# Four decoder sequences on one core: the order of steps planned anew, the key-tile fills made steps, the first loads in another order

### Which function is being tuned?

```python
x = _layernorm(x + _L0_attn_ref(x, ...))               # causal linear attention, 16 heads of 8, q and k through elu + 1
x = _layernorm(x + _L0_xattn_ref(x, ctx_1024, ...))    # softmax attention over the 154 context rows
x = _layernorm(x + _L0_ffn_ref(x, ...))                # x @ sign(w).T * scale + bias, clipped
x = _layernorm(x + _L1_attn_ref(x, ...))               # full softmax self-attention, 512 x 512 per head
x = _layernorm(x + _L1_xattn_ref(x, ctx_1024, ...))    # softmax attention over the context
x = _layernorm(x + _L1_ffn_ref(x, ...))                # ifft(fft(x) @ w) + bias, here one 128 x 128 matrix
```

### What was edited?

The simulated transfers share one channel: each begins when the channel is free, takes its bytes (768 KB for q or k) over 205 GB/s, and is seen 1.5 us later. `rank` now weighs the remaining way to the end (WAY 0.6) and puts sequences one behind the other by 25 each; LEAD, SLACK, START and FIRST have new values. The fills of the key tiles become steps "keys" in ScalarE's order, with a broadcast column of w_lin as the operand that is scaled by zero. The constant table is loaded without the Fourier tables first, then w_lin, and the contexts' loads move from ScalarE's queue to the end of SyncE's.

```diff
-        "cos": np.cos(k),
-        "sin": np.sin(k),
-        "nsin": -np.sin(k),
         "state0": in_group & (r[:, None] // QUAD % 2 == 0),
         "state1": in_group & (r[:, None] // QUAD % 2 == 1),
         "head": (r[:, None] % QUAD // DH == np.arange(J)[None, :]),
         "ones": (r[:, None] == MAX_ROWS + np.arange(TILE)[None, :]),
         "tailmask": (r[:, None] % TAIL >= P - TAIL_AT),
         "eps": EPS_DEN * (r[:, None] % HALF == DH),
+        "cos": np.cos(k),
+        "sin": np.sin(k),
+        "nsin": -np.sin(k),
...
+    if kind == "keys":
+        return [("act", 1.95)]
...
-        return [("pe", .9), ("act", .6), ("dve", .65), ("put", 1.05), ("get", 1.4)]
+        return [("pe", .9), ("act", .6), ("dve", .65), ("put", 1.85), ("get", 1.65)]
     if kind == "kx":
-        return [("pe", .3), ("act", .3), ("dve", .3), ("put", 1.05), ("get", 1.4)]
+        return [("pe", .3), ("act", .3), ("dve", .3), ("put", 1.85), ("get", 1.65)]
...
-        return [("pe", .46), ("act", .5), ("put", .36), ("get", .7)]
+        return [("pe", .46), ("act", .5), ("put", .45), ("get", .6)]
...
-SETTLE = {"pe": .25, "act": .17, "dve": .14, "pool": .12, "sp": .1, "put": 2.4, "get": 2.6}
+KBYTES = {"q": 768, "k": 768, "kx": 231, "shift": 16}
+GBPS = 205.
+LATENCY = 1.5
+SETTLE = {"pe": .25, "act": .17, "dve": .14, "pool": .12, "sp": .1, "put": 5., "get": 5.}
...
+        if kind == "xscores" and step[4] == 2:
+            return [(("prep", "ffn0"), 0), (("prep", "ffn1"), 2)]
...
+    preps += [("keys", c, e) for c in range(CONTEXTS) for e in range(TILE)]
...
-        t = end[x, n - 1] if n else FIRST.get(x, FIRST.get(x[0], 0.) if x[0] == "prep" or x[2:] in ((LIN,), (X0,)) else 0.)
+        t = end[x, n - 1] if n else FIRST.get(x, FIRST.get(x[0::2], FIRST.get(x[0], 0.)))
...
+        if x[0] in ("k", "kx") and n == 4:
+            for e in range(TILE):
+                key = "keys", out.context[x[1], block_of(x[2])], e
+                if (key, 0) not in end:
+                    return None
+                t = max(t, end[key, 0])
...
-        return LEAD.get((x[0], n), LEAD.get(x[0], 0.)) - (PREP_LATE if x[0] == "prep" else STAGGER * x[1]) + \
+        return LEAD.get((x[0], n), LEAD.get(x[0], 0.)) - (PREP_LATE if x[0] in ("prep", "keys") else STAGGER * x[1]) + \
             WAY * length(x, n)
...
-        end[x, n] = begin + dur + SETTLE[kind]
+        if kind in ("put", "get"):
+            dma_free = max(dma_free, begin + .35) + KBYTES[x[0]] * 1.024 / GBPS
+            end[x, n] = dma_free + LATENCY
+        else:
+            end[x, n] = begin + dur + SETTLE[kind]
...
-WAY = 0
-STAGGER = 0
+WAY = 0.6
+STAGGER = 25
 IDLE = 100.
 PREP_LATE = 0.
 WIDE_LATE = 0.
-START = {"pe": 8., "act": 6., "dve": 8., "pool": 6., "sp": 9.}
-FIRST = {"xt": 11., "kx": 14., "prep": 26.}
-SLACK = {"pe": 0.1, "dve": 0.35, "act": 0.35}
-LEAD = {"max": 50, "shift": 180, "scores": -20, "xscores": -20, "lin_scores": 30, "values": 100, "xvalues": 10,
-        "lin_values": -80, "norm": 10, "turn": -20, "y": 70, "ln": -120, "xt": -20, "q": 20, "k": 60, "v": 20,
-        "kx": 110, "vx": 40, "bias": -40, "state": 120, "planes": -50, "ktok": -100}
+START = {"pe": 5., "act": 5., "dve": 5., "pool": 26., "sp": 15.}
+FIRST = {("xt", 0, LIN): 5.5, ("xt", 1, LIN): 7., ("xt", 2, LIN): 8.5, ("xt", 3, LIN): 10., ("k", LIN): 8.5,
+         ("q", LIN): 8.5, ("v", LIN): 8.5, "prep": 26., "keys": 25.}
+SLACK = {"pe": 0.1, "dve": 0.1, "act": 0.15}
+LEAD = {"shift": 40, "scores": -30, "xscores": -10, "lin_scores": -20, "values": -40, "xvalues": 160,
+        "lin_values": 80, "norm": 10, "turn": 170, "y": 60, "ln": -170, "k": 200, "v": 50, "kx": -40, "vx": -120,
+        "bias": -50, "state": 80, "planes": 50, "ktok": 30}
...
-            sp.dma_start(C[:, :], const[:, 0:CONST_AT["later"][0]]).then_inc(tables_in, 16)
+            n = CONST_AT["cos"][0]
+            sp.dma_start(C[:, 0:n], const[:, 0:n]).then_inc(tables_in, 16)
+            sp.dma_start(WL[:, :], w_lin).then_inc(lin_in, 16)
             sp.dma_start(LATER, const[:, CONST_AT["later"][0]:CONST_AT["later"][1]]).then_inc(mask_in, 16)
-            sp.dma_start(WL[:, :], w_lin).then_inc(lin_in, 16)
...
+            sp.dma_start(C[:, n:], const[:, n:CONST_AT["later"][0]]).then_inc(weights_in, 16)
+            for s in range(B):
+                sp.dma_start(CT[s][:, :], ctxT[s]).then_inc(ctx_in[s], 16)
...
-                        sp.wait_ge(keys_set, TILE * (c + 1))
+                        for e in range(TILE):
+                            sp.wait_ge(*passed(("keys", c, e), 0))
...
-                act.dma_start(CT[s][:, :], ctxT[s]).then_inc(ctx_in[s], 16)
             act.wait_ge(tables_in, 16)
-            for c in range(CONTEXTS):
-                for e in range(TILE):
-                    nc.scalar.activation(KM[c][:, :, e, :], over(C[:, 0:T if WIDE[c] else S], NG), ACT.Identity,
-                                         bias=table["ones"][:, e:e + 1], scale=0.0).then_inc(keys_set, 1)
             for step, n in ORDER["act"]:
                 kind, s, layer = step[:3]
                 bank = BANK[PLAN.bank_of[step]] if step in PLAN.bank_of else None
+                if kind == "keys":
+                    _, c, e = step
+                    act.wait_ge(lin_in, 16)
+                    nc.scalar.activation(KM[c][:, :, e, :], over(WIDE_ROW, NG), ACT.Identity,
+                                         bias=table["ones"][:, e:e + 1], scale=0.0).then_inc(sems["keyed"], 1)
```

More of the change, by code:

```diff
@@ L231, in needs @@
     kind, s = step[:2]
-    if kind == "prep":
+    if kind in ("prep", "keys"):
         return []
@@ L367, in plan @@
     turned, planes = [], []
+    dma_free = 0.
     left = {}
@@ L554, in signal @@
             return "probs"
+        if kind == "keys":
+            return "keyed"
         if kind in ("q", "k", "kx"):
@@ L684, in build @@
         cleared = sem("cleared")
-        keys_set = sem("keys_set")
         stored = sem("stored")
@@ L759, in split_parts @@
             return room[:, 0:S], room[:, S:2 * S]
-        NW = 24
+        NW = 25
         FIRST_USED = sorted(range(CONTEXTS), key=lambda c: [c != PLAN.context[s, 0] for s in range(B)], reverse=False)
         N_ZERO = 3
+        first = WL[:, 0:1]
+        WIDE_ROW = bass.AP(tensor=first.tensor, offset=first.offset, ap=[list(first.ap[0]), [0, T]])
         N_TABLES = 1
```

### What did one profiled run look like?

The page is one execution under the profiler, slowest core; times in us unless marked ns, Lnnn a source line. Parts: engine busy times, 40 slices in busy tenths (PEclk is TensorE's granted clock), DMA queues, the critical chain, the costliest instruction groups (busy, mean ns, idle before and its releaser), DMA issues.

```text
span 727.5 us, 10995 instructions
## 1 busy us (share of the span) xinstructions
PE 632.3 (87%) x4130; PEld 349.3 (48%) x4130; DVE 379.0 (52%) x929; ACT 376.2 (52%) x555; POOL 82.9 (11%) x150
## 2 busy tenths in 40 slices
PE   1899989898999589995999669999599989997981
PEld 1577666454775234552445435445344445443531
DVE  0521336363444269862777347876298457423612
ACT  6534535535148510554645736547455756674462
POOL 6300100001002200002000300001200100000122
PEclk9999989889599975998999969999899999998995
DMA  7000221313000730006000550002400160031000
GB/s 191 1 2 3 67 48 31 88 29 91 1 5 7 199 82 2 3 13 165 1 2 3 149 138 4 3 1 77 114 27 3 46 158 4 4 84 30 5 25 19
DMA packets 30147, 34.96 MB, mean 48 GB/s; under 512 B 4368, under 2 KB 17296, under 8 KB 30096
## 3 DMA queue, kind: packets, MB, share of 16 engines
q1 hardware_dynamic: 27408, 32.90, 17.6%
q10 hardware_dynamic: 2688, 1.36, 0.6%
HBM read 18.34 MB, written 15.92 MB: 47 GB/s over the span
## 4 chain that ended last, share of the span: by engine, by line
PE 77%; DMA 7%; ACT 5%; DVE 4%; issue 3%; SPq 3%; ACTq 1%; POOL 0%; POOLq 0%
PE BANK L1254 12%; PE BANK L1256 8%; PE OTP L1309 8%; PE SC L1276 7%; PE SC L1219 5%; DMA QS<-QD 4%; PE OTP L1324 4%; PE SC L1290 4%; PE SC L1294 4%; PE OTP L1321 4%; PE BANK L1346 3%; PE OTP L1238 3%; PE SC L1214 3%; DMA QD<-OT 2%; PE BANK L1158 2%
## 5 line engine op out<-in xcount | busy, mean ns | idle before, releaser
L968 ACT ACTIVATE PR<-SC 128x1024 f32<-128x1024 f32 x192 | 190.9, 1022 | 158.8 <-PE SC L1276 95.6
L1069 DVE TENSOR_REDUCE NEG<-BANK 128x1 f32<-128x512 f32 x256 | 158.1, 683 | 52.7 <-PE BANK L1254 52.7
L1073 DVE TENSOR_REDUCE NEG<-BANK 128x2 f32<-128x308 f32 x256 | 105.8, 472 | 74.3 <-PE BANK L1256 73.8
L1254 PE MATMUL BANK<-KM,QS 120*128 120x512 f32 x256 | 106.9, 491 | 34.3 <-DMA QS<-QD 32.7
L1254 PEld LDWEIGHTS BANK<-KM,QS 120*128 120x128 f32 x256 | 48.6, 205 | 101.8 <-DVE NEG L1069 59.7
L1256 PE MATMUL BANK<-KM,QS 120*128 120x308 f32 x256 | 76.2, 378 | 17.5 <-issue 16.9
L1276 PE MATMUL SC<-QS,KM 122*128 122x512 f32 x256 | 84.6, 421 | 0.7 <-ACT PR L968 0.7
L1256 PEld LDWEIGHTS BANK<-KM,QS 120*128 120x128 f32 x256 | 46.4, 208 | 61.6 <-DVE NEG L1073 28.2
L1309 PE MATMUL OTP<-PR,VA 128*32 128x512 f32 x512 | 70.6, 624 | 3.7 <-ACT PR L968 3.7
L959 ACT ACTIVATE PR<-SC 128x1024 f32<-128x1024 f32 x32 | 32.8, 1024 | 64.8 <-PE SC L1219 64.7
L1276 PEld LDWEIGHTS SC<-QS,KM 122*128 122x128 f32 x256 | 47.2, 199 | 16.8 <-ACT PR L968 8.4
(11 more groups left out here) (122 smaller groups left out, 679.8 us busy)
## 6 DMA issues: line engine op xcount, KB each, us to landing
QD<-OT SPq DMA_DIRECT2D x36, 256.0 KB, 3.3
QS<-QD SPq DMA_DIRECT2D x48, 192.0 KB
KD<-QS SPq DMA_DIRECT2D x12, 256.0 KB, 3.0
KM<-KD SPq DMA_DIRECT2D x16, 192.0 KB
KD<-Z SPq DMA_DIRECT2D x24, 77.0 KB, 2.2
KM<-KD SPq DMA_DIRECT2D x32, 57.8 KB
X<-in_x_dram ACTq DMA_DIRECT2D x4, 256.0 KB, 6.7
out_dram<-X SPq DMA_DIRECT2D x4, 256.0 KB, 2.3
```

Of the source, the lines that this page charges most:

```text
L968: nc.scalar.activation(PR[:, slot, 2 * half:2 * half + 2, :], place[:, :, :], ACT.Exp, scale=SCALE)\
L1069: nc.vector.tensor_reduce(NEG[c][:, b, qt, 2 * at + u:2 * at + u + 1], bank[:, :], AX.X, ALU.max, negate=True).then_inc(sems["reduced"], 1)
L1073: nc.vector.tensor_reduce(NEG[c][:, b, qt, first:first + 2 * TILE - 1:2], bank[:, 0:TILE * S].rearrange("p (e n) -> p e n", e=TILE), AX.X, ...
L1254: ins = mm(bank[:, :], QS[c][r, at // TILE, g, t], KM[c][r, g, at % TILE, :], start=True, stop=True)
```

### How fast was the old version?

| | before |
|---|---|
| median of 3 runs | 728.92 us (719.64 to 734.19) |
| profiled execution, its own time | 729.27 us |
| its span | 727.5 us |
| TensorE matmul busy | 632.3 us (87%) |
| VectorE busy | 379.0 us (52%) |
| ScalarE busy | 376.2 us (52%) |
| GpSimd busy | 82.9 us (11%) |
| mean granted TensorE clock | 0.919 |
| DMA | 34.96 MB, mean 48 GB/s |

### What was predicted before the run?

The prediction took TensorE to bound the kernel, busy 632 of 727.5 us. Its sum was 728.9 - 9 (head) - 24 (middle waits) - 5 (clock) + 10 (stagger at the end) = 701 us, range 681 to 725.

### What happened to the run time?

The kernel now needs 8.1% less time.

| | before | after |
|---|---|---|
| median | 726.85 us (719.64 to 734.19, 4 runs) | 667.31 us (660.47 to 668.28, 4 runs) |
| ratio to before | | 0.9191, 95% interval 0.9086 to 0.9297 |
| profiled execution, its own time | 729.27 us | 666.98 us |
| its span | 727.5 us | 665.2 us |
| TensorE matmul busy | 632.3 us | 615.1 us |

The medians and ranges in this document are over all executions, while the ratios leave out those more than 1.5% above the fastest of the same kernel, so the two can differ a little.

A forecast was written before the change was run, and what follows sets the result against it.

The forecast's parts named there:

- Direction, place and mechanism: Whole kernel: matmuls unchanged, only holes and what follows them can be filled; work that hides a transfer is kept for it.
- half back: Middle: of 49.6 us that TensorE waits for q tiles (32.7) and presumably cross keys (16.9), half returns, -24 us.
- the head: Kernel start: key-tile fills moved later and w_lin loaded second start the first projection at 9 to 10 us, -9 us.
- the tail: Kernel end: with the new stagger the last sequence finishes with less company and one exchange stands bare, +10 us.
- the price of the clock: Behind holes the granted clock is low, costing 5.3 and 3.0 us; of the 8, -5 us was counted.
- three windows: Low-clock stretches: 0.52 over 11 us, 0.77 after the 403 to 423 hole, and 268 to 290, where nothing returns.
- middle: Between head and tail: -24 us from waits half covered and -5 us from the clock, -29 together.

### Why the prediction missed

**The main cause of the outcome.** TensorE no longer stands still for the exchange of q and k through DRAM. Before, it waited 32.7 us for gathered q tiles and 16.9 us in holes on the other line of the row maxima that no releaser was named for; after, 4.1 us of such waits are left. That these waits, with the low clock behind them, have the size of the gain is shown by a run that left every step of the old order in place and moved only the first 128 columns of q and k (the rest of that attention left out): it took 657.1 us, against 723.4 for the old order with full transfers. The new order under the same short transfers took 660.0 us.

**Direction, place and mechanism held.** The forecast said that the change can only fill holes and the low clock after them, and that a plan with truer transfer times keeps work for the time they travel. The trace of one exchange before shows how far the old plan was off: issues of SyncE, the last transfer on the chain, and the window.

```profile
...
325.40 1.89 SPq L812 DMA_DIRECT2D KD<-QS  x3
328.66 1.81 SPq L812 DMA_DIRECT2D QD<-OT  x3
330.59 1.79 SPq L827 DMA_DIRECT2D KM<-KD  x4
333.34 1.54 SPq L827 DMA_DIRECT2D QS<-QD  x4
...
```

```profile
...
334.51 9.06 DMA QS<-QD
...
```

```profile
...
325.00:344.00 19.00, 10.13 (x59) 5.89 (x59) 6.00 (x24) 8.99 (x14) 4.10 (x9) 0.91 0.67 167
...
```

Its steps write k and q and gather both back, four times 768 KB. From the first write of q at 328.66 us to the landing of its last gather at 343.57 us it took 14.9 us, where the old plan believed in 7.45 (3.45 for the write, 4.0 for the gather). TensorE ran out of work and was busy for 10.1 us of 19.

**The first step that failed: "half back".** The forecast took 24 us of the 49.6. Nearly all came back: between the head (the first 34 us) and the tail (the last 96 us of the span) TensorE's idle time fell from 54.4 to 10.2 us, by 44 us. Nothing in the rows said that only half could be covered; halving was caution without a row behind it. In the kernel after TensorE was busy for 14.00 us of 14.00 while transfers ran at 211 GB/s.

**The second: the price of the clock was mis-sized.** It is as large a miss as the first. The forecast read the price off three windows and counted 5 us. A plain comparison was at hand, the mean granted clock of 0.919: between the two levels of full and half, that is half clock for 16% of the span, 118 us. The same 4130 matmuls took 17.2 us less after the change although the new head lost about 10 us to the clock (an estimate, below), so outside the head some 27 us came back. The run of the old order with short transfers shows that most of this hangs on the holes: busy time fell by 22 us with the order unchanged.

The Trainium skill, page "TensorE: Matmul & The Clock Gate", section "HAM oscillation — how this bites in real kernels", says that waits for transfers can make the work behind each of them start at the low clock. The traces agree: with the holes taken out, the mean clock rose from 0.919 to 0.963.

**The third: the head was counted at -9 us and was worth nothing.** The first projection did move from 19.5 to 7.9 us (9 to 10 were forecast), and TensorE's idle time in the first 34 us fell by about 8 us. But the earlier start brought four VectorE copies into the time in which GpSimd clears the q tiles; the slowest such copy took 3.82 us instead of 0.48. TensorE ran dry behind them for 2.6 us and then worked for 22 us at half clock, where sixteen matmuls that take 1.16 us at full clock took 2.08; that took about 10 us back. With the old order and only the head changed, the kernel took 730.3 us against 724.0. With the new order and GpSimd's clearing held back until the copies were made, it took 649.4 us instead of 667.3, and the clock stayed full through the head. The forecast looked at ScalarE, where the work left, and not at what the freed engines would run into.

The Trainium skill, page "SBUF — State Buffer", section "SBUF: two separate sides", says that VectorE in some of its modes and GpSimd share a port pair as an exclusive lock, and that the later one waits for the other's whole instruction. The trace agrees: three memsets took 11.11 us, 3.7 each, and the longest copy beside them took 3.82 us.

**The tail was counted at +10 us and is near that.** Over the last 96 us of the span TensorE is idle for 30.3 us after the change and was for 23.6 before it: +7 us. The forecast gave the new stagger between sequences as the reason; no run changed the stagger alone, so the size was met and the reason is not shown. The windows of middle and tail, before and then after:

```profile
...
34.00:631.50 597.50, 543.14 (x3663) 306.08 (x3661) 336.82 (x791) 307.96 (x458) 46.93 (x84) 0.92 0.19 48
631.50:727.50 96.00, 72.41 (x396) 33.71 (x392) 32.65 (x122) 47.71 (x77) 16.38 (x32) 0.87 0.12 31
...
```

```profile
...
34.00:569.20 535.20, 524.99 (x3595) 296.04 (x3593) 331.93 (x795) 327.77 (x473) 51.38 (x93) 0.97 0.21 53
569.20:665.20 96.00, 65.70 (x349) 32.34 (x345) 33.73 (x114) 39.56 (x68) 11.85 (x23) 0.88 0.11 30
...
```

In sum, head +2 (8 us of idle won, some 10 lost to the clock), middle -71 (44 idle, 27 clock), tail +7 give the 62 us between the spans; the forecast had -9, -29 and +10. The split of the clock between head and middle is an estimate, and the clock of the tail is counted with the middle.

**What stays open.** Which of the ranking constants does the work was not taken apart. The new transfer times with the old constants took 723.9 us, without waits for gathered tiles but with 76.8 us idle, part of it the head's clash of VectorE and GpSimd. The new constants with the old times took 756.8 us. So each of the two was needed beside the other in the forms that were run: with the new times planned, the new constants alone make 667.3 us of 723.9. The constants of either kernel may simply suit the times that they were used with; no run chose constants anew.

### What carries over to other kernels?

When an order is planned from durations, the plan is as good as its slowest assumption: check each planned time against the trace, and above all whether the plan lets transfers overlap freely that slow each other in the trace. To price the waits for transfers, shorten the transfers and leave the order alone; that shows what these waits cost in this order, clock included (66 us here). It is no floor for other orders: with full transfers and an undisturbed head the new order took 649.4 us, less than the 657.1 of that run. When work is moved forward, look at what all other engines do at the new time, not only at the engine that becomes free.

### What was not expected of the hardware?

- A VectorE copy of 128x512 float32 took 0.48 us alone and up to 3.82 us while GpSimd cleared 128x4096 float32 in 3.7 us; other VectorE instructions in that time, such as one of 128x512 out of a matmul's result bank at 0.68 us, were as fast as ever.
- The clock does not return just because TensorE is busy again. After the stall of 2.6 us in the new head it stayed at half for 22 us, 13.00 busy of 13.00 at 0.50 from 34 to 47 us; in the kernel that avoided the stall the windows from 20 to 60 us are all at 1.00, with matmuls of the same kinds. So one short stall cost more in clock (about 10 us) than in idle time. The length of the stall does not set how long the low clock lasts: with the old order and the new head TensorE stood still for 8.0 us, until 26.5 us, and the clock was back at 1.00 in the window from 38 to 40 us.
- The clock row of a profile can read 1.00 in the first microseconds while the matmuls run at half pace: in the kernel after eight matmuls took 1.88 us at 11.5 us and eight of the same kind 1.16 us at 14.1 us, both under 1.00.
